# A gated delta-rule attention layer with experts on 8 cores: the last two levels of the triangular inverse with 66 weight columns, the corner's transpose by a product, and a new order of all engines and DMAs

**Profiler page.** How to read it: one execution, slowest core, us unless ns; L and a number is a source line. 1 busy time by engine, 2 the same in 40 slices (tenths; PEclk the granted TensorE clock), 3 DMA queues, 4 the chain that set the end, 5 groups by cost and what they waited for, 6 DMA issues and landing times.

```text
span 1062.3 us, 19631 instructions; the slowest of 8 cores (1050.6 to 1062.3 us)
## 1 busy us (share of the span) xinstructions
PE 936.6 (88%) x6572; PEld 832.0 (78%) x6572; DVE 683.8 (64%) x1546; ACT 530.7 (50%) x1207; POOL 689.6 (65%) x978
## 2 busy tenths in 40 slices
PE   4577988879999999999989898989898988878995
PEld 2466878769898988788869797979797978756884
DVE  4346574738585858585846667666676766423998
ACT  2674555536464646465645565656565641212330
POOL 3278684847777777777775868686868586322341
PEclk9686999989999999999998999999999999975998
DMA  4203223120202030313030202031302020510210
GB/s 113 71 1 80 9 51 38 28 65 24 71 24 71 23 71 24 71 24 71 24 70 24 71 23 72 21 73 24 71 23 52 23 51 23 169 45 1 61 30 20
DMA packets 128739, 50.45 MB, mean 47 GB/s; under 512 B 69760, under 2 KB 124032, under 8 KB 128640
## 3 DMA queue, kind: packets, MB, share of 16 engines
q1 hardware_dynamic: 128640, 49.20, 20.1%
HBM read 37.06 MB, written 12.12 MB: 46 GB/s over the span
## 4 chain that ended last, share of the span: by engine, by line
PE 60%; POOL 10%; DMA 8%; DVE 8%; ACT 7%; issue 6%; SPq 0%; POOLq 0%; DVEq 0%; ACTq 0%
PE a L1438 16%; PE ch L1438 9%; PE lvF L1438 8%; PE tiL L1438 8%; PE lvL L1438 7%; PE tiF L1438 6%; DMA wh<-in_heads 4%; DVE pre L983 2%; POOL FF L597 2%; PE a L1524 2%; POOL sinv L518 2%; ACT L727 2%; POOL fsp L507 1%; DMA TT<-scr_TT 1%; POOL NTK L594 1%
## 5 line engine op out<-in xcount | busy, mean ns | idle before, releaser
L983 DVE SCALAR_TENSOR_TENSOR pre<-a,const,pre 128x1023 f32<-128x1023 f32 (+1 forms) x144 | 158.4, 1100 | 96.7 <-ACT pre L706 95.4
L594 POOL TENSOR_TENSOR NTK<-NTK,PB 128x256 f32<-128x256 f32 x192 | 125.5, 653 | 123.8 <-issue 116.7
L1438 PE MATMUL lvF<-FF,NTK 128*128 128x128 f32 (+3 forms) x896 | 128.0, 288 | 17.1 <-POOL FF L597 17.1
L1438 PEld LDWEIGHTS lvF<-FF,NTK 128*128 128x128 f32 (+3 forms) x896 | 112.7, 186 | 20.6 <-POOL FF L597 20.4
L832 ACT COPY U<-ch 128x128 f32<-128x128 f32 x128 | 33.9, 265 | 189.8 <-PE ch L1438 188.2
L1438 PE MATMUL lvL<-FL,NTK 128*128 128x64 f32 (+3 forms) x896 | 108.8, 265 | 3.2 <-DVE NTK L1028 2.7
L597 POOL TENSOR_TENSOR FF<-FF,PB 128x512 f32<-128x512 f32 x96 | 107.8, 1123 | 0.0
L1438 PEld LDWEIGHTS lvL<-FL,NTK 128*128 128x128 f32 (+3 forms) x896 | 102.4, 184 | 3.7 <-POOL FL L597 3.5
L594 POOL TENSOR_TENSOR NTK<-NTK,dd 128x256 f32<-128x256 f32 x32 | 27.2, 851 | 92.2 <-PE lvF L1438 92.2
L1438 PE MATMUL a<-xh,whh 128*128 128x512 f32 (+1 forms) x192 | 78.8, 410 | 8.6 <-DVE pre L983 8.6
L1438 PE MATMUL ch<-R,TT 128*128 128x128 f32 x256 | 60.8, 321 | 24.1 <-DVE R L1152 24.0
(11 more groups left out here) (316 smaller groups left out, 2644.1 us busy)
## 6 DMA issues: line engine op xcount, KB each, us to landing
wh<-in_heads SPq DMA_DIRECT2D x16, 512.0 KB, 7.5
scr_A<-NTK SPq DMA_DIRECT2D x32, 256.0 KB, 2.4
TM<-scr_T SPq DMA_DIRECT2D x16, 512.0 KB, 4.1
TT<-scr_TT SPq DMA_DIRECT2D x16, 512.0 KB, 5.4
fsp<-in_experts SPq DMA_DIRECT2D x6, 384.0 KB, 3.6
ow<-in_o_w SPq DMA_DIRECT2D x16, 128.0 KB, 3.4
wh<-in_experts SPq DMA_DIRECT2D x3, 384.0 KB, 3.3
R<-in_xT SPq DMA_DIRECT2D x2, 512.0 KB, 8.7
```

The costliest lines, as they stand in the source:

```text
L594: nc.gpsimd.tensor_tensor(kl, kl, bcast(pl[:, :, 1:2], [P, C * HALF // n, n]), ALU.mult)
L983: nc.vector.scalar_tensor_tensor(dst, src, w, dst, ALU.mult, ALU.add).then_inc(conv_done if back == HALO else conv_step, 1)
L1438: return nc.tensor.matmul(o, l, r, start=start, stop=stop)
```

**Timings so far.**

| what | value |
|---|---|
| time, median of 3 runs | 1068.07 us (1066.73 to 1080.77) |
| profiled execution, its own time | 1064.03 us |
| its span, slowest core (core 3) | 1062.3 us |
| spans of the 8 cores | 1050.6 to 1062.3 us |
| PE busy | 936.6 us, 88% of the span |
| PEld (weight loads) busy | 832.0 us, 78% |
| POOL busy | 689.6 us, 65% |
| DVE busy | 683.8 us, 64% |
| ACT busy | 530.7 us, 50% |
| share of the chain that ended last | PE 60%, POOL 10%, DMA 8%, DVE 8%, ACT 7%, issue 6% |
| granted TensorE clock, mean of core 3 | 0.941 |

**Task.**

```python
def step(S, inp):                       # per head, over T tokens; Dk = Dv = 128, H = 16
    q_t, k_t, v_t, g_t, b_t = inp
    S = S * jnp.exp(g_t)[..., None]
    err = v_t - jnp.einsum('bhk,bhkv->bhv', k_t, S)
    S = S + b_t[..., None, None] * (k_t[..., None] * err[..., None, :])
    o_t = jnp.einsum('bhk,bhkv->bhv', q_t, S)
    return (S, o_t)
# around it
q, k, v = silu(short_conv(x @ W)) of 4 taps; q and k are l2-normalised
gk = -exp(A_log) * softplus((x @ f_w1 @ f_w2) + dt_bias); beta = sigmoid(x @ b_w)
gate = x @ g_w1 @ g_w2 + g_b2
o = o * rsqrt(mean(o * o) + 1e-5) * o_norm_w * sigmoid(gate)
x = layernorm(x + o @ o_w)              # x: (4, 1024, 256)
x = layernorm(x + experts(x))           # 16 experts, the best 2 of each token, and a shared one
```

**Modification.** Level 5 and 6 of the inverse. `x_` at level 6 takes 66 columns of NT as weights (the upper half of the result, and two that are written and not read), into a new buffer XU with zeros below. `t_` at level 5 takes 66 columns of TT, and `add_t` adds to half of the partitions. `tt_` at level 5 is no transpose of TM any more but a product of XLW and TT with 66 weight columns, written beside the result of `t_` in the same bank; it waits for `copy_x` and for `copy_tt` of level 4, not for `add_t`, and `copy_tt` of level 5 becomes two instructions, one for each block.

The order. In all engines' lists the calls are put in another order, and the border of a pass is moved: in the chunk chain, the calls from chunk 1 or 2 on stand in the next pass, so do levels 4 (F), 5 and 6 of the products, and the projections of v and q. Behind the loop stands what is left of these for the last heads. On the DMA queue, the weights of the next head are fetched between `fetch_blocks` and `send_solved`, and `fetch_solved` follows `send_solved` at once. GpSimd computes the columns' factors in another order, with nb ahead of nk. The diff is cut: of the order it shows the lists of the DMA queue and of TensorE, old and new, without what stands behind the loop. Those of GpSimd, ScalarE and VectorE follow TensorE's in the main and are left out, as is the new order in the columns' factors.

```diff
@@ -130,11 +130,14 @@
         FF = sb("FF", [P, 3, 2, C, P])
         PB = sb("PB", [P, 2, HALVES, C * (P - 1)])
         NTHI = HALVES * HIGH * C * P
-        NTK = sb("NTK", [P, NTHI + 3 * HALVES * C * P])
+        LOWW = NTHI + WIDER
+        KRW = LOWW + HALVES * C * P
+        NTK = sb("NTK", [P, KRW + 2 * HALVES * C * P])
         NT = NTK[:, 0:NTHI].rearrange("p (s l b n) -> p s l b n", s=HALVES, l=HIGH, b=C)
-        NTlo = NTK[:, NTHI:NTHI + 1024].rearrange("p (s b n) -> p s b n", s=HALVES, b=C)
-        KR = NTK[:, NTHI + 1024:].rearrange("p (w s b n) -> p w s b n", w=2, s=HALVES, b=C)
+        NTlo = NTK[:, LOWW:KRW].rearrange("p (s b n) -> p s b n", s=HALVES, b=C)
+        KR = NTK[:, KRW:].rearrange("p (w s b n) -> p w s b n", w=2, s=HALVES, b=C)
         XLW = sb("XLW", [P, HALVES, C * HALF + WIDER])
+        XU = sb("XU", [P, HALVES, C * HALF + WIDER])
         XL = XLW[:, :, 0:C * HALF].rearrange("p s (b n) -> p s b n", b=C)
         TM = sb("TM", [P, HALVES, C, P])
...
             return bank[:, 0:C * HALF].rearrange("p (b n) -> p b n", b=C)
 
+        def upper(bank):
+            return bank[:, C * HALF:].rearrange("p (b n) -> p b n", b=C)
...
@@ -422,18 +428,19 @@
 
             zero_images()
             for h in range(-1, H):
-                m = h + 2
+                m, n = h + 2, h + 1
+                fetch_blocks(h)
                 weights(m)
-                send_nb(h)
-                fetch_nb(h)
-                send_low(h, L)
-                send_low(h, F)
-                fetch_blocks(h)
                 send_solved(h)
+                fetch_solved(h)
+                send_nb(n)
+                fetch_nb(n)
+                send_low(n, L)
+                send_low(n, F)
                 if h > 1:
                     out_weights(h)
-                fetch_solved(h)
-
+            sp.wait_ge(t_in, 16 * H)
+            sp.wait_ge(tt_in, 16 * H)
...
@@ -824,7 +845,11 @@
             @of_head(1)
             def copy_x(l, h, s):
                 act.wait_ge(x_mm[s], hi(h, l))
-                nc.scalar.copy(XL[:, s], narrow(TI[s])).then_inc(x_done[s], 1)
+                if l < LEVELS - 1:
+                    nc.scalar.copy(XL[:, s], narrow(TI[s])).then_inc(x_done[s], 1)
+                else:
+                    wait(act, tt_mm[s], hi(h - 1, l))
+                    nc.scalar.copy(XU[HALF:, s, 0:C * HALF], TI[s][0:HALF, 0:C * HALF]).then_inc(x_done[s], 1)
 
             @of_head(0)
             def copy_u(p, g):
...
@@ -1053,10 +1090,13 @@
                 if l < LEVELS - 1:
                     n = 1 << l
                     left, _ = pairs(TM[:, s], n)
+                    add = blocked(narrow(TI[s]), n)
                     dve.wait_ge(t_mm[s], mid(h, l))
                     if l > LOW:
+                        dve.wait_ge(tt_mm[s], hi(h, l))
                         dve.wait_ge(t_add[s], mid(h, l - 1))
-                    nc.vector.tensor_tensor(left, left, blocked(narrow(TI[s]), n), ALU.add).then_inc(t_add[s], 1)
+                        left, add = TM[0:HALF, s, :, 0:n], narrow(TI[s])[0:HALF, :, 0:n]
+                    nc.vector.tensor_tensor(left, left, add, ALU.add).then_inc(t_add[s], 1)
 
             @of_head(1)
             def copy_tt(l, h, s):
@@ -1065,9 +1105,16 @@
                 if l > LOW:
                     dve.wait_ge(tt_copied[s], hi(h, l - 1))
                 _, right = pairs(TT[:, h % 2, s], n)
-                if l < LEVELS - 1:
+                if l == LOW:
                     _, new = pairs(quad(TI[s]), n)
                     by_nb(right, new, h, s, n).then_inc(tt_copied[s], 1)
+                elif l < LEVELS - 1:
+                    dve.wait_ge(t_mm[s], mid(h, l))
+                    for m in range(HALF // n):
+                        at = 2 * m * n
+                        ins = nc.vector.tensor_tensor(TT[at:at + n, h % 2, s, :, at + n:at + 2 * n], upper(TI[s])[m * n:(m + 1) * n, :, m * n:(m + 1) * n],
+                                                      bcast(nb[at:at + n, h % 2, s].unsqueeze(2), [n, C, n]), ALU.mult)
+                    ins.then_inc(tt_copied[s], 1)
                 else:
 
                     by_nb(right[0:HALF], blocked(narrow(TI[s])[0:HALF], n), h, s, n, HALF).then_inc(tt_copied[s], 1)
...
@@ -1576,10 +1703,15 @@
                     wait(pe, tt_copied[s], hi(h - 1, LEVELS - 1))
                 else:
 
+                    pe.wait_ge(t_add[s], mid(h, l - 1))
                     pe.wait_ge(tt_copied[s], hi(h, l - 1))
                 left, _ = pairs(TM[:, s], n)
                 for b in range(C):
-                    ins = mm(narrow(TI[s])[:, b], NT[:, s, l - LOW, b], left[:, b])
+                    if l < LEVELS - 1:
+                        ins = mm(narrow(TI[s])[:, b], NT[:, s, l - LOW, b], left[:, b])
+                    else:
+                        at = ((s * HIGH + l - LOW) * C + b) * P + HALF
+                        ins = mm(narrow(TI[s])[0:WIDE, b], NTK[:, at:at + WIDE], left[:, b])
                 ins.then_inc(x_mm[s], 1)
 
             @of_head(1)
@@ -1589,24 +1721,28 @@
                     pe.wait_ge(x_done[s], hi(h, l))
                     if l == LOW:
                         pe.wait_ge(tt_in, 16 * (h + 1))
+                    rows = P if l == LOW else WIDE
                     for b in range(C):
-                        ins = mm(narrow(TI[s])[:, b], TT[:, h % 2, s, b], XL[:, s, b])
+                        ins = mm(narrow(TI[s])[0:rows, b], TT[:, h % 2, s, b, 0:rows], XL[:, s, b])
                     ins.then_inc(t_mm[s], 1)
 
             @of_head(1)
             def tt_(l, h, s):
 
-                if l < LEVELS - 1:
+                if l == LOW:
                     pe.wait_ge(t_add[s], mid(h, l))
                     for b in range(C):
                         ins = nc.tensor.transpose(quad(TI[s])[:, b], TM[:, s, b], ident[:])
                 else:
                     pe.wait_ge(x_done[s], hi(h, l))
-                    _, right = pairs(TT[:, h % 2, s], 1 << l)
+                    pe.wait_ge(tt_copied[s], hi(h, l - 1))
                     if h == 0:
                         pe.wait_ge(s_nt, 2)
+                    _, right = pairs(TT[:, h % 2, s], 1 << l)
+                    x = XU if l == LEVELS - 1 else XLW
+                    to = narrow(TI[s]) if l == LEVELS - 1 else upper(TI[s])
                     for b in range(C):
-                        ins = mm(narrow(TI[s])[0:WIDE, b], XLW[:, s, b * HALF:b * HALF + WIDE], right[:, b])
+                        ins = mm(to[0:WIDE, b], x[:, s, b * HALF:b * HALF + WIDE], right[:, b])
                 ins.then_inc(tt_mm[s], 1)
 
             @of_head(0)
@@ -1719,78 +1855,109 @@
 
             for h in range(-1, H):
                 n, p, o = h + 1, h - 1, h - 2
-                proj_f(n, L)
-                x_(4, p, L)
-                proj(n, CK)
-                x_(4, p, F)
-                proj_f(n, F)
-                t_(4, p, L)
-                level(0, h, F)
-                level(0, h, L)
-                tt_(4, p, L)
-                proj_g(n)
-                t_(4, p, F)
-                x_(5, p, L)
-                level(1, h, F)
-                t_(5, p, L)
-                level(1, h, L)
-                proj(n, CV)
-                tt_(4, p, F)
-                tt_(5, p, L)
-                level(2, h, F)
                 if n == 0:
                     betas()
+                x_(6, o, F)
+                level(4, p, F)
+                u_(o, 1)
+                tt_(6, o, F)
+                s_(o, 1)
+                y_(o, 2)
+                level(5, p, L)
+                u_(o, 2)
+                proj(h, CV)
+                s_(o, 2)
+                y_(o, 3)
+                level(6, p, L)
+                out_(h - 3, 0)
+                level(5, p, F)
+                u_(o, 3)
+                turn_k(p, L)
+                s_(o, 3)
+                out_(h - 3, 1)
+                y_(o, 4)
+                level(0, h, L)
+                u_(o, 4)
+                s_(o, 4)
+                proj(h, CQ)
+                y_(o, 5)
+                level(6, p, F)
+                proj_f(n, L)
+                u_(o, 5)
+                level(1, h, L)
+                x_(4, p, L)
+                s_(o, 5)
+                x_(4, p, F)
+                turn_qk(h, KL)
+                turn_qk(h, KF)
+                y_(o, 6)
+                turn_k(p, F)
+                t_(4, p, F)
+                u_(o, 6)
+                t_(4, p, L)
+                turn_qk(h, QF)
+                s_(o, 6)
+                level(0, h, F)
+                y_(o, 7)
+                tt_(4, p, L)
+                diag(h)
+                x_(5, p, L)
+                tt_(4, p, F)
+                u_(o, 7)
+                turn_v(h, L)
+                turn_v(h, F)
+                proj_f(n, F)
+                level(1, h, F)
+                level(2, h, L)
+                t_(5, p, L)
+                tt_(5, p, L)
+                outputs(o)
```

(183 more changed lines are left out.)

302 lines of the change are left out of this document (160 added, 142 removed).

**Effect.**

| kernel | median | runs | range |
|---|---|---|---|
| before | 1072.68 us | 10 | 1066.12 to 1132.73 us |
| after | 1160.78 us | 10 | 1153.55 to 1178.87 us |

What follows compares the result with a forecast made beforehand. The prediction took TensorE to bound the steady passes, busy for 56.90 of 60 us, so a pass ends when its list is through. 1068 - 25 - 12 - 12 + 15 = 1034, put at 1037 us, 8 times in 10 between 1008 and 1066.

Steps and rivals of the forecast that it cites:

- the term for the DMA queue: Inverse's way through DRAM, level 3 to TM: about 26 us against about 26 us of work between; 15 us added for waits.
- The prediction's strongest way to the slow side: Solved blocks 4 to 5 us late in 16 passes, convolutions 1 to 2 us: costs 96 against 49 saved; slower, 0.10.
- Fewer weight columns: `x_` level 6, `t_` level 5: 1.64 us a head less, 0.08 back; 25 us over 16 heads, nearly all on the path.
- The chunk chain's waits on R and U: Chunk chain, 38.8 us of waits: links directly behind what they need fall from about five to three a pass; 12 us off.
- The wait for FF: Level 6 (F) right behind level 5 (F), 17.1 us in 15 passes: two projections' work now between; 12 us off.
- The prediction's own terms: Whole kernel: 1068 - 25 - 12 - 12 + 15 = 1034 us, put at 1037 as new waits are easier to miss.

**Why the prediction was wrong.**

It forecast 1037 us, faster by 3%, and the kernel took 1160.8, slower by 8.1%. The interval (1008 to 1066) and the direction both missed. "Before" and "the changed kernel" below are the two that were timed; "the wide store" is one edit, applied to either.

**The main cause is the small store of nb, 1024 pieces of 4 bytes to DRAM, in its new place.** For each head a store writes the scaling factors nb, and a fetch brings them back in another layout. In the old order of the DMA queue it went out behind three loads, in the new one it goes alone. In the 20 us after its issue TensorE's semaphore updates arrive late, on each of the eight cores, by up to 11.6 us: 245 to 332 us a core in sum, against 0 to 5 us before. VectorE and ScalarE, which copy the products, begin late; TensorE stands still at the next product that needs a copy (10.5 to 67.5 us a core for two of these copies alone), and comes back at half its clock for some 5 us. With that store alone written as 128 rows of 32 bytes, read back in 4-byte pieces, and nothing left out (the wide store), the changed kernel took 1029.4 us, with no update over 0.3 us late. So the store's form costs the new order 131 us (1160.8 - 1029.4). The same edit in the kernel before gave 1046.8 us, 26 us under the 1072.7 of the main series (31 under before on its own chip, 0.973). The difference of about 105 us is what the change woke up, against a gain of some 17 us in all the rest; the measured loss is 88 us.

**The step that failed** is the term for the DMA queue. The prediction took the new queue to cost 15 us, as waits for the inverse's blocks on their way through DRAM, and did not look at the store of nb, which the new list moves from behind the weights to a place of its own. Those waits for blocks don't show: in the changed kernel, with either store, no wait of TensorE for them longer than 0.4 us is on the record. In place of +15 stood +105 us. That is the price of the store as a whole; how it splits between the late updates and the queue's wait for the store isn't shown. The prediction's strongest way to the slow side (solved blocks 4 to 5 us late in each pass, convolutions held up, 1115 us) was not what happened either. With the fetch of nb, and the queue's wait for it, moved behind the low blocks, the changed kernel still took 1166.1 us with the same late updates, and the blocks were fetched no earlier, as the copies that they are stored from were held by those updates. Late blocks can hold a pass in their own right, though: with the weights fetched ahead of the store the late updates fell to 81 to 147 us a core, ScalarE waited 93.5 to 127.8 us a core for the low blocks, and the time was 1152.9 us. In the changed kernel as it is ScalarE waits 19.3 to 68.3 us for them, with the wide store 0.5 to 3.8, so this may be a part of the 105 us.

**Fewer weight columns: right as work, and only with the new order as time.** The forecast was 25 us less, nearly all on the path. With the wide store in both, TensorE's busy time fell from 934.7 to 906.9 us, 27.8 us less. But with the new products alone in the old order the kernel took 1.0053 of before (1.0007 to 1.0099): in 300 us there were 4.87 us less of work, and TensorE was idle instead. "Nearly all on the path" was wrong there: a pass that the small store left alone took 52.5 to 52.7 us instead of 52.9, and not 1.56 us less. TensorE's 94% busy share in those 300 us (281.5 of 300) was no proof that a pass ends when its list is through.

**The chunk chain's waits on R and U: the right size, given back elsewhere.** R (a sum that VectorE makes) and U (a copy that ScalarE makes) are what the chain's next product needs. Forecast 12 us less, as fewer links stand directly behind what they need. With the wide store in both, TensorE's waits on R and U went from 36.1 to 26.1 us, 10 less. But new waits stand behind the additions to the state, SL and SF, for the two halves of the tokens: 21.6 us in the new order, where the old one has some 4 us. The prediction counted only the links that improve.

**The wait for FF: right.** FF is the decayed factor that GpSimd makes for the next level's products. Forecast 12 us less, as more work stands between levels 5 and 6. The wait of level 6 behind level 5 went from 16.7 to 2.9 us with the wide store in both (17.1 to 1.9 in the kernels as timed). Here, too, a new wait grew beside it: 15 waits of 1.0 us, 15.7 us in all, for NTK, the buffer that the levels' products are copied into.

**The sum without the store.** Busy time -27.8, TensorE's idle time +10.5 (from 110.2 to 120.7): the span is 17.3 us shorter, and the times say 17.4 (13 if each is taken against before on its own chip; one run of the changed kernel, four of the other). The prediction's own terms come to -34. It was too hopeful by a factor of two before the store came in. The new order with the old products was not run, so how the gain splits between products and order isn't shown.

The profile of before did hold a trace of the culprit. The store is there with 1024 small pieces and a fetch that follows its issue by 12 us, and a few passes of 57 to 63 us stand among those of 52.9; with the store gone, or wide, they are gone. Nothing in it showed that TensorE's updates would be held.

On the store's slowness by itself: the Trainium skill, DMA: Bandwidth & Descriptors, in the section "Anatomy of one DMA — SWDGE (gpsimd) path", puts the fixed cost of a DMA that GpSimd issues at about 2.0 us, most of it the receipt that the last byte has landed, and warns that the ordering of the semaphore behind the data "can cause a surprisingly long delay especially when the write target is HBM". This store is issued by SyncE. The trace agrees in kind, and its number is much larger for this pattern: packets gone 1.5 us after the issue in most passes, the waiting fetch issued 8.5 to 20.1 us after it. On reading the late update: the Trainium skill, Perfetto Trace Analysis, in the section "Tensor Engine Instruction (MATMUL, LD_WEIGHTS)", says that TensorE's end in a profile is an estimate, and that its semaphore update is pushed only when PSUM has acknowledged all bytes. The trace agrees that the two are apart: a product recorded as ended at 555.60 us had its update at 562.86. So a late update may also be a product that really ended late.

**What stays open.** Why the same store, in flight in both orders, holds the updates in nearly every pass of the new order and hardly ever in the old one. That it goes alone explains a part: with the store alone on the queue in the old order, the kernel took 1099.9 us against 1058.4, with 5 to 20 late updates a core. With the weights ahead of it in the new order the late sum fell to a third or a half. What else of the new order it takes, and whether the product, its acknowledgement or the update itself is held inside the chip, no run here tells apart. Nor does one tell whose store holds a core: on four cores 25 to 52 of the late updates belong to products that ended after the core's own store had landed, while the stores of others may still have been in flight. And every time here is of an execution whose events were recorded; with the 4-byte store some of these records are missing (102 to 172 of the store's 256 completions are there in the changed kernel, 235 to 254 before, all 256 with the wide store). Whether the recording takes part in the delay no run shows.

**What to carry to other kernels.**

- When a change reorders a DMA queue, look at every transfer whose place changes, small ones first: how many pieces of how many bytes, what goes out right ahead of it, and what work is under way until it lands. A store of 4 KB in 4-byte pieces, made once a head, cost 131 us here, and the same 4 KB in rows of 32 bytes cost nothing that could be seen. Put the small pieces on the side that reads from DRAM into SBUF.
- Where a wait is put down to a copy, and the copy's own wait to "remote", compare the recorded end of the product with the time at which its semaphore went up. Where the two are microseconds apart, neither the copying engine nor the order of its list made the wait.
- Less work on the busiest engine shortens nothing until the order lets its links move up: these products gave nothing in the old order, and some 17 us together with the new one once the store was wide.

**What the runs showed of the hardware.**

- With a store of 1024 pieces of 4 bytes to DRAM, the fetch that waits for it was issued 8.5 to 20.1 us after the store (the changed kernel, all cores), though most of its packets are gone after 1.5 us. With 128 rows of 32 bytes it was issued 1.4 us after the store in most passes of the changed kernel, and 3.5 at most.
- In the 20 us after such stores, which all eight cores make at about the same time, TensorE's semaphore updates can arrive up to 11.6 us late on each core, while further products are started (four were recorded as ended between 555.60 and 558.14 us, with no update until 562.86). Those of the other engines are not late, and their instructions last no longer than usual by over 0.9 us. With wide rows, in either order, no update was late by over 0.3 us.
- After such a stop of 6 us TensorE was granted 0.50 of its clock, 1.2 GHz. Over the whole run the mean clock of the profiled core was 0.885, and 0.92 with the wide store; the same 6700 products took 937.1 us of busy time against 906.9.
